# Router scores spread to all partitions through memory instead of through TensorE, and the counts moved behind the rows' low part

**Trace summary.** One profiled execution on the slowest core, in us unless ns is written; L12 is line 12 of the kernel. 1 busy time (PEld: TensorE's weight loads), 2 busy tenths in 40 slices (PEclk: granted clock), 3 DMA queues, 4 the chain that ended last, 5 costly groups with the idle time before them and its releaser, 6 DMA issues.

```text
span 370.6 us, 8030 instructions
## 1 busy us (share of the span) xinstructions
PE 355.6 (96%) x2632; PEld 199.6 (54%) x2632; DVE 298.1 (80%) x938; ACT 314.1 (85%) x393; POOL 92.7 (25%) x93
## 2 busy tenths in 40 slices
PE   7999999998999999999999999999999999999982
PEld 6754454543645464545645464545645456557672
DVE  5974336887988879889989898889878896679896
ACT  4578988988888989899989899899989898898861
POOL 4010011201621026210631035210630025120234
PEclk9999999999999999999999999999999999999998
DMA  7479587759889599869889789969868788770011
GB/s 210 172 201 165 119 201 197 217 115 238 173 226 279 143 214 219 280 154 243 163 227 281 165 216 209 279 164 222 175 184 266 164 214 217 166 153 2 2 59 57
DMA packets 61083, 68.11 MB, mean 184 GB/s; under 512 B 29377, under 2 KB 46145, under 8 KB 61057
## 3 DMA queue, kind: packets, MB, share of 16 engines
q1 hardware_dynamic: 61056, 67.78, 72.7%
HBM read 39.98 MB, written 27.26 MB: 181 GB/s over the span
## 4 chain that ended last, share of the span: by engine, by line
PE 67%; DVE 13%; DMA 10%; SPq 3%; issue 3%; ACT 3%; POOL 1%; DVEq 0%
PE ps_m L587 23%; PE ps_o L730 21%; PE ps_s L707 14%; DMA xn_blocks<-xn 5%; PE ps_o L779 4%; DMA xn_b<-xn_blocks 3%; PE ps_s L757 3%; ACT pr L962 2%; SPq L465 2%; DMA qk_st<-qk_parts 2%; DVE stats L1127 1%; SPq L437 1%; DVE xn L1193 1%; DVE split L1294 1%; PE ps_m L683 1%
## 5 line engine op out<-in xcount | busy, mean ns | idle before, releaser
L962 ACT ACTIVATE pr<-ps_s 128x1024 f32<-128x1024 f32 x256 | 248.8, 1028 | 27.2 <-PE ps_s L707 22.1
L730 PE MATMUL ps_o<-pr,v_x 128*32 128x512 f32 x896 | 107.9, 598 | 0.3 <-DVE v_in L1347 0.2
L707 PE MATMUL ps_s<-qk_st 48*128 48x512 f32 x448 | 84.1, 450 | 2.6 <-DMA qk_st<-qk_parts 1.9
L707 PEld LDWEIGHTS ps_s<-qk_st 48*128 48x128 f32 x448 | 36.5, 184 | 65.9 <-ACT pr L962 50.7
L730 PEld LDWEIGHTS ps_o<-pr,v_x 128*32 128x32 f32 x896 | 23.3, 109 | 49.6 <-issue 48.4
L1766 POOL TENSOR_TENSOR att_t<-att,att_t 128x512 fp32r<-128x512 f32 x13 | 16.9, 1303 | 107.8 <-ACT att_t L955 107.8
L1277 DVE TENSOR_TENSOR split<-ps_m,split 128x512 fp32r<-128x512 f32 x32 | 22.0, 686 | 12.8 <-ACT split L948 12.8
L587 PE MATMUL ps_m<-wv,xn_t 128*128 128x256 f32 x192 | 26.8, 289 | 0.0
L587 PEld LDWEIGHTS ps_m<-wv,xn_t 128*128 128x128 f32 x192 | 23.7, 188 | 5.2 <-issue 5.1
L1761 POOL TENSOR_TENSOR rstd<-ve,minus_half 128x2 f32<-128x2 f32 x14 | 9.8, 700 | 64.8 <-DVE ve L1250 64.8
L1319 DVE STREAM_TRANSPOSE o_x<-ps_o 128x512 f32<-128x512 f32 x28 | 20.0, 713 | 6.9 <-PE ps_o L730 6.4
(11 more groups left out here) (153 smaller groups left out, 504.4 us busy)
## 6 DMA issues: line engine op xcount, KB each, us to landing
qk_st<-qk_parts SPq DMA_DIRECT2D x62, 256.0 KB, 4.4
qk_parts<-split SPq DMA_DIRECT2D x28, 512.0 KB, 4.5
qk_st<-qk_parts SPq DMA_DIRECT2D x62, 128.0 KB, 5.3
out<-y_out SPq DMA_DIRECT2D x15, 256.0 KB, 4.1
x_in<-in_L_attn_x SPq DMA_DIRECT2D x7, 512.0 KB, 4.6
x<-in_L_attn_x SPq DMA_DIRECT2D x7, 512.0 KB, 4.8
xn_blocks<-xn SPq DMA_DIRECT2D x6, 512.0 KB, 3.4
xn_b<-xn_blocks SPq DMA_DIRECT2D x24, 128.0 KB, 3.3
```

Of the source, the lines that this page charges most:

```text
L707: mm = nc.tensor.matmul(ps_s[:, n % 2, tile * S:(tile + 1) * S], k_st[rows, pair, kc * P:(kc + 1) * P], q_st[rows, pair, :], start=True, s ...
L730: mm = nc.tensor.matmul(ps_o[j * VW:(j + 1) * VW, :], v_x[:, kc, GROUP * g + j, :], pr[:, p, kk, j, :], start=kc == 0, stop=kc == TC - 1)
L962: nc.scalar.activation(pr[:, r % 2, kk, 2 * pair:2 * pair + 2, :].rearrange("p j q -> p (j q)"), ps_s[:, n % 2, :], ACT.Sigmoid, scale=SCA ...
```

**Starting point.**

- Median of 3 runs: 373.0 us (370.82 to 373.02)
- The profiled execution's own time: 372.4 us
- Its span in the trace: 370.6 us
- Granted TensorE clock: 0.996 of full speed
- PE busy: 355.6 us (96%)
- PEld busy (weight loads): 199.6 us (54%)
- VectorE (DVE) busy: 298.1 us (80%)
- ScalarE (ACT) busy: 314.1 us (85%)
- GpSimd (POOL) busy: 92.7 us (25%)
- DMA: 68.11 MB, 72.7% of 16 engines' span
- Chain that ended last: PE 67%, DVE 13%, DMA 10%, SPq 3%, issue 3%, ACT 3%

**Computes.**

```python
# x: (8, 512, 256)
def attn(x, Wq, Wk, Wv, Wo):
    q, k, v = (proj(W) for W in (Wq, Wk, Wv))          # 16 heads of 16
    w = sigmoid(einsum('bhqd,bhkd->bhqk', q, k) * 16 ** -0.5)
    w = w / (w.sum(axis=-1, keepdims=True) + 1e-6)
    return einsum('bhqk,bhkd->bhqd', w, v).reshape(x.shape) @ Wo.T

def ffn(x, w_router, w_block):
    scores = einsum('bld,d->bl', x, w_router)
    _, top_idx = top_k(scores, 384)                     # of 512 tokens
    selected = take_along_axis(x, top_idx[:, :, None], axis=1)
    processed = gelu(einsum('bkd,de->bke', selected, w_block))
    return x.at[batch_idx, top_idx].set(processed)      # the other rows stay x

x = x + attn(layernorm(x), Wq, Wk, Wv, Wo)
x = x + ffn(layernorm(x), w_router, w_block)
```

**Change tried.** For batches 0 to 5 the job `sc` is gone from TensorE, and so is ScalarE's copy. In quad 4 ScalarE's queue writes the 128 x 4 scores to memory, in the order (p t); SyncE's queue then reads the 2 KB back to all 128 partitions, behind the loads of the rows' second half and ahead of the spills of the next batch's projections. `s_row` is therefore read with a stride of four elements. Batch 6 keeps TensorE's way in the last step. On VectorE the counts for chunks 0 and 1 now follow `turn_rows(1)` and `lo_rows(0)`, and the counts for chunks 2 and 3 follow `take_values(b + 1, 0)`, ahead of `lo_rows(1)`.

```diff
-JOBS = [job for job in EARLY_JOBS if job[1] not in ("nt", "xt")]
+JOBS = [job for job in EARLY_JOBS if job[1] not in ("nt", "xt", "sc")]
...
+    score_d = nc.dram_tensor("scores", (P * TC,), F32, kind="Internal").ap()
...
+            def scores_from_memory(value):
+
+                sp.wait_ge(score_out, value["scores_out"])
+                sp.dma_start(s_row[:, :], score_d.rearrange("(a n) -> a n", a=1).broadcast_to([P, S])
+                             ).then_inc(score_in, 16)
...
                     rows_to_memory(value, 1)
                     stack(value, 1, range(1, 2))
                     rows_from_memory(value, 1)
+                    scores_from_memory(value)
                     spill(value, 0)
                     spill(value, 1)
                     stack(value, 0)
...
-            def take_scores(b):
-                act.wait_ge(ready["sc"], nth(b, 1))
-                nc.scalar.copy(s_row[:, :], ps_m[BANK["sc", 0]][:, :]).then_inc(taken["sc"], 1)
+            def scores_to_memory(b):
+
+                act.wait_ge(scored, nth(b, 1))
+                act.dma_start(score_d.rearrange("(p t) -> p t", t=TC), score[:, :]).then_inc(score_out, 16)
...
+                        if not is_last(b) and r == 4 and on[-1]:
+                            scores_to_memory(b - 1)
...
             def count_higher(b, chunks):
 
-                dve.wait_ge(taken["sc"], nth(b, 1))
+                if isinstance(b, int) and b == LAST - 1:
+                    dve.wait_ge(taken["sc"], 1)
+                    by_chunk = s_row[:, :].rearrange("q (t p) -> q t p", t=TC)
+                else:
+                    dve.wait_ge(score_in, nth(b, 16, 15))
+                    by_chunk = s_row[:, :].rearrange("q (p t) -> q t p", t=TC)
                 for t in chunks:
                     own = score[:, t:t + 1]
+                    places = higher[:, t, 0:S].rearrange("q (t p) -> q t p", t=TC)
                     if t > 0:
-                        nc.vector.tensor_scalar(higher[:, t, 0:t * P], s_row[:, 0:t * P], own, None, ALU.is_ge,
+                        nc.vector.tensor_scalar(places[:, 0:t, :], by_chunk[:, 0:t, :], own, None, ALU.is_ge,
                                                 ALU.add, accum_out=count[:, t, 0:1])
-                    nc.vector.tensor_scalar(higher[:, t, t * P:S], s_row[:, t * P:S], own, None, ALU.is_gt, ALU.add,
+                    nc.vector.tensor_scalar(places[:, t:TC, :], by_chunk[:, t:TC, :], own, None, ALU.is_gt, ALU.add,
                                             accum_out=count[:, t, 1:2])
-                    op = nc.vector.scalar_tensor_tensor(higher[:, t, S:S + P], s_row[:, t * P:(t + 1) * P], own,
+                    op = nc.vector.scalar_tensor_tensor(higher[:, t, S:S + P], by_chunk[:, t, :], own,
                                                         before[:, :], ALU.is_equal, ALU.mult,
                                                         accum_out=count[:, t, 2:3])
...
                 if on[-1]:
 
+                    turn_rows(b - 1, 1)
+                    lo_rows(b - 1, 0)
                     count_higher(b - 1, (0, 1))
-                    lo_rows(b - 1, 0)
-                    turn_rows(b - 1, 1)
-                    count_higher(b - 1, (2, 3))
                 if isinstance(b, int) and b == LAST - 1:
                     split_rest(b + 1, 2)
                 if on[1]:
                     take_values(b + 1, 0)
+                if on[-1]:
+                    count_higher(b - 1, (2, 3))
+                    lo_rows(b - 1, 1)
                 if on[0] and not on[-1]:
                     normalise(b, 2)
...
                 if on[-1]:
-
-                    lo_rows(b - 1, 1)
                     choose(b - 1)
                     normalise(b, 2)
```

More of the change, by code:

```diff
@@ L255, in layer @@
         scored = sem("scored")
+        score_out = sem("score_out")
+        score_in = sem("score_in")
         ready = {k: sem(f"{k}_ready") for k in PER}
@@ L493, in values @@
                 if on[-1] and on[1]:
+                    value["scores_out"] = nth(b - 1, 16, 15)
                     for i in range(2):
@@ L631, in job @@
                     (_, k2, i2, _, off2), back = user
-                    pe.wait_ge(taken[k2], nth(b + back + off2, PER[k2], i2))
+                    pe.wait_ge(taken[k2], 1 if k2 == "sc" else nth(b + back + off2, PER[k2], i2))
                 ps = ps_m[bank]
@@ L1072, in behind @@
                         hi_part(kind, b + off, i, xn2_t, bank)
-                    elif kind == "sc" and not is_last(b):
-                        take_scores(b + off)
                     elif kind == "h" and is_last(b):
@@ L1529, in take_scores @@
             def take_scores(b):
-                dve.wait_ge(ready["sc"], nth(b, 1))
+                dve.wait_ge(ready["sc"], 1)
                 nc.vector.tensor_copy(s_row[:, :], ps_m[BANK["sc", 0]][:, :]).then_inc(taken["sc"], 1)
```

**Effect.** The kernel now needs 9.5% more time.

The changed kernel takes 408.1 us (median of 4 runs, 406.6 to 408.4) against 372.6 us before (four runs, 370.8 to 373.0): 1.095 times as long, with a 95% interval from 1.091 to 1.099. That is 35.5 us slower. One of the four runs of the kernel without a stride, further down, was in a slower state at a lower clock and is left out of its median, which with that run would be 391.8 us, 16.4 us less than the changed kernel's, as the expectation for the stride alone has it.

What follows compares the result with a forecast made beforehand. TensorE, busy 96% of the span, was taken to bound the kernel: a wait of some 1.0 us against 0.41 won, net loss 0.6 us in each of six batches, 3.6 in all, giving 376.5 us, range 370.5 to 382.5.

Steps and rivals of the forecast that it cites:

- its likeliest case: Whole kernel: a time within 1% of before, chance 0.45, against 0.40 for slower and 0.15 for faster by over 1%.
- What leaves TensorE is won: 6 x 0.41 us: TensorE, ahead of the next projection: four score transposes removed, 0.41 us in each of six batches, 2.5 us won.
- TensorE bounds the kernel, and a wait put before it is time lost: TensorE, busy 96% of the span: an instruction removed is time won, a wait before one lost; other engines have some room.
- The loads of the second half land after 3.9 us, so VectorE is idle for 1.6 us: VectorE before the rows' second-half turn: loads land about 214.4, low part ends about 221.5, TensorE waits some 1.0 us.
- VectorE does the same pieces in a new order: VectorE's step, formerly gapless from 212.73 to 219.87: same pieces, now beginning with the turn of the rows' second half.
- The score row lands by 215.7: Score row, behind the second-half loads in the same queue: if later than 215.7, TensorE's wait grows by as much.

**Why the prediction was wrong.**

The prediction was 376.5 us, from 370.5 to 382.5; it was 408.1. The direction of its sum was right, the size was a tenth (3.6 us against 35.5), and its likeliest case, at 0.45, was a time within 1%. **The main cause, measured: VectorE finished the second low part of the rows, on which the second half of the router block's matmuls waits, 5.6 us later in the middle step than before, and TensorE, which bounds this kernel, stood 4.6 us for it and then ran at half clock; TensorE's waits for this one low part went from 0.2 to 22.9 us.** Of that lateness 3.3 us were VectorE's wait for the loads of the rows, 1.7 us the counts at a stride of four elements, and 0.7 us the score row. With the low part merely put ahead of the last two counts, the changed kernel took 396.7 us and that wait was 6.9 us.

- *What leaves TensorE is won: 6 x 0.41 us.* In the trace this held: the next projection follows the scores' matmuls without the transposes. The 2.5 us are there, under a loss fourteen times as large.
- *TensorE bounds the kernel, and a wait put before it is time lost.* Right, but a wait cost more than its length. At a granted clock of 1.00 before the wait and 0.50 after it, 12 matmuls took 2.90 us in place of 1.70. TensorE's busy time over the span grew by 8.5 us, and its mean clock fell from 0.996 to 0.964. The prediction had no term for that. Not all of the growth need be clock: with the stride alone the busy time grew by 2.5 us at a clock of 0.996.
- *The loads of the second half land after 3.9 us, so VectorE is idle for 1.6 us.* Here the first step failed. 3.9 us was a median over two kinds of load. In the kernel before, the loads of the first half of the rows landed in 2.1 us and those of the second in 4.8 us, in the very step that was read. With VectorE's new order alone, and the scores as before, VectorE was idle for 2.2 us in that step and TensorE waited 1.96 us where some 1.0 had been forecast; in the changed kernel, with the loads landing after 5.2 us, VectorE was idle for 3.3 us. And one middle step, taken six times, was not the sum: VectorE had waited for these loads in the first three steps of the kernel before already, and with the new order alone TensorE waited 3.3 us in each of the first two. That kernel took 386.1 us: the new order by itself costs 14.1 us, where 3.6 had been forecast for the whole change.
- *VectorE does the same pieces in a new order.* This failed too, and in the changed kernel it was the largest term. They are not the same pieces: the score row is now read with a stride of four elements, and the diff says so. The 128x512 count took 1.20 us in place of 0.74 in the middle step, and the counts of one batch 1.74 us more. The changed kernel with the stride taken out, and with it the right order of the scores, took 391.1 us, 17.0 us less.
- *The score row lands by 215.7.* Named as a condition, at a price of as much as it is late; no landing time was given for it. The row came 0.70 us after VectorE was ready for it, because a write of 2 KB took 5.8 us to land, and the read could only be issued then. That is a small part of the lateness only because the loads had made VectorE wait already; in the old order the same row was waited for 32.9 us.
- *What the transfers do to the rest.* The prediction had no term for SyncE's queue standing for the write, nor for the traffic. With the write and the read added to the kernel before, into a tile that nobody reads, the kernel took 381.0 us, 8.9 us more than before.

The terms don't add up one by one. The order alone cost 14.1 us, the transfers alone 8.9, the stride alone 6.4; that is 29.4 us, less 2.5 won, against 35.5 measured. The stride was worth 6.4 us in the kernel before, where VectorE still had 1.0 us of slack in the middle step, and 17.0 us where the late loads had used it up. Taken as steps one upon the other, in one of several possible orders, they are: the new order 14.1 us (372.0 to 386.1), then the scores through memory without a stride 5.0 (386.1 to 391.1), then the stride 17.0 (391.1 to 408.1). With the scores through memory and read with the stride, but VectorE's work in the old order, the kernel took 417.5 us, so there the new order saves 9.4 us. How the 8.9 us of the transfers divide between the held queue and the traffic itself was not tried apart. Nor did any run write the scores in the order (t p), chunk by chunk, which would let the counts read them without a stride and keep the result.

**What to carry to other kernels.**

When a change moves an instruction, look for what its position hid: here the counts hid a DMA landing for which VectorE then stood 2.2 to 3.3 us in a middle step, and the landing has to be read for the very transfers that will be waited for, not from a median over all that share a line. Read the access patterns of a diff as closely as its order, since "the same work" at another stride cost 6.4 us by itself and 17.0 us on top of the others. And where several delays meet in front of the same consumer, the first one eats the slack, and a later one costs in full, here with TensorE's clock on top.

**What the runs showed of the hardware.**

**A stride of 16 bytes.** VectorE's counts over float32 in SBUF took 0.47 us for 128 elements and 1.20 us for 512 at a stride of four elements, so 1.90 ns for each further element; without a stride, 0.34 and 0.74 us, so 1.04 ns. ScalarE's copy of 512 elements went from 592 to 1,089 ns when its output had this stride. The Trainium skill says (SBUF — State Buffer, the note in "Door 1: The DMA port swizzle") that SBUF is accessed in lines of 16 bytes and that each access that crosses to a new line pays a penalty; by that rule the traces agree, as every element here lies on a new line; no run here tried another stride. The same note counts a stride of up to four float32 as free; in these runs a stride of exactly four was not, and the measurement decides.

**A small write is not a quick one.** The write of 2 KB from 128 partitions, 16 bytes from each, landed after 5.3 us in the median, while the read of 256 KB back took 3.7 us. The Trainium skill puts a fixed cost of about 2 us on a transfer that GpSimd issues, most of it the receipt from the memory written, and adds that the delay can be long where that is HBM (DMA: Bandwidth & Descriptors, "Anatomy of one DMA — SWDGE (gpsimd) path"). This write was issued by ScalarE, so the figure is for another path; its time was not one of bytes either, but at 5.3 us more than twice that fixed cost, with other transfers in flight.

**The clock after a wait is not the same each time.** With the new order alone, one step waited 1.96 us and ran its next 12 matmuls in 2.65 us, another waited 1.95 us and ran them in 1.67. In the changed kernel without the stride, waits of 2.03, 2.31 and 2.40 us were followed by 2.84, 1.66 and 2.72 us for such 12 matmuls. In the changed kernel the five waits of 3.9 to 5.3 us were all followed by slower matmuls, from 2.03 to 2.90 us.
